# Attention scores in two 64-row halves of TensorE, with score and maxima jobs interleaved by head parity

## The diff under test

Each head gets 64 rows of its own, even heads the lower half and odd heads the upper: 48 of terms, then two of maxima. Q no longer holds zeros for the other head. A score or maxima matmul thus has 48 or 50 rows in one half of the array. The mask is split in two sets of 64 rows, added by two matmuls a job, the second only to the last 64 columns of each block. Jobs with several heads now hold heads of one parity. Score job k of head t and maxima job k of the head three behind (of the other parity) are issued alternately. GpSimd's selects cover 512 columns instead of 256, four for two pairs of heads instead of eight.

```diff
         hT = sb("hT", [P, 2, T])
         rope = sb("rope", [P, 4, T])
         parts = sb("parts", [P, 2, 3, T], BF16)
-        Qt = sb("Qt", [P, 2, 2, PAIRS, T], BF16)
+        Qt = sb("Qt", [P, 2, PAIRS, T], BF16)
         Kt = sb("Kt", [P, 2, PAIRS, T], BF16)
         V = sb("V", [P, 2, QT * H, 32])
-        nmx = sb("nmx", [P, 2, QT, 8])
+        nmx = sb("nmx", [P, 2, QT, 2, 4])
         mpart = sb("mpart", [P, 2, QT, MROWS, 8], BF16)
         mrow = sb("mrow", [2 * 8, T], BF16)
-        PT = sb("PT", [P, 4, 2, PTW])
+        PTf = sb("PT", [P, 8 * (W013 + 2 * P)])
+        PT = PTf[:, 0:8 * W013].rearrange("p (j h n) -> p j h n", j=4, h=2)
+        PT2 = PTf[:, 8 * W013:].rearrange("p (j h n) -> p j h n", j=4, h=2)
         Y = sb("Y", [P, 2, GROUPS, T])
         RB = sb("RB", [P, GROUPS, T])
         den = sb("den", [P, H * T // P])
...
                     wait(f"fill{hf}", 64 * b)
                 for hh in range(2):
                     js = slice(4 * hf, 4 * hf + 4)
+                    rows = slice(64 * hh, 64 * hh + TROWS)
                     src = [qk_scr[par, t, hh].rearrange("s (f j) t -> (s f) j t", j=PAIRS)[:, js] for t in range(2)]
-                    sp.dma_start(Qt[hh:TROWS:2, par, hh, js, :], src[0]).then_inc(s[f"fill{hf}"], 16)
-                    sp.dma_start(Kt[hh:TROWS:2, par, js, :], src[1]).then_inc(s[f"fill{hf}"], 16)
+                    sp.dma_start(Qt[rows, par, js, :], src[0]).then_inc(s[f"fill{hf}"], 16)
+                    sp.dma_start(Kt[rows, par, js, :], src[1]).then_inc(s[f"fill{hf}"], 16)
 
             def max_out(b, hf):
 
                 wait("mrow_sb", 2 * b + hf + 1)
                 if not isinstance(b, int) or b > 0:
-                    wait(f"m_in{hf}", 16 * b)
+                    wait(f"m_in{hf}", 32 * b)
                 sp.dma_start(m_scr[hf].rearrange("m hh j t -> (m hh j) t"), mrow[:, :]).then_inc(s["mrow_out"], 16)
 
             def max_rows(b, par, hf):
 
                 wait("mrow_out", 16 * (2 * b + hf + 1))
-                sp.dma_start(Qt[TROWS:TROWS + MROWS, par, :, 4 * hf:4 * hf + 4, :], m_scr[hf]).then_inc(s[f"m_in{hf}"], 16)
+                for hh in range(2):
+                    first = 64 * hh + TROWS
+                    sp.dma_start(Qt[first:first + MROWS, par, 4 * hf:4 * hf + 4, :], m_scr[hf, :, hh]).then_inc(s[f"m_in{hf}"], 16)
 
             def den_in(sl, par):
 
...
                     mm = pe.matmul(misc[:, P * a:P * a + P], hT[:, par, P * a:P * a + P], wv[:, :], start=True, stop=True)
                 mm.then_inc(s["v_ps"], 1)
 
-            def max_scores(b, par, h, some):
-
-                if h % 8 == 0:
+            def max_job(b, par, h, k):
+
+                if h % 8 == 0 and k == 0:
                     pe.wait_ge(s[f"fill{h // 8}"], 64 * b + 64)
-                first = [0, 2, 5, 7][h % 4] + JOBS4 * (h // 4)
-                jobs = [(3, [h]), (2, [h])]
-                if h % 2:
-                    jobs.append((1, [h - 1, h]))
-                if h % 4 == 3:
-                    jobs.append((0, [h - 3, h - 2, h - 1, h]))
-                for k, (qt, heads) in list(enumerate(jobs))[some]:
-                    n = first + k
-                    bank = S[:, EXP_BANKS + n % MAX_BANKS, :]
-                    last = n - MAX_BANKS if n >= MAX_BANKS else max(k for k in range(NJ) if k % MAX_BANKS == n) - NJ
-                    pe.wait_ge(s["job_free"], NJ * b + last + 1 + MAX_BANKS)
-                    w = P * (qt + 1)
-                    for e, g in enumerate(heads):
-                        pe.matmul(bank[:, e * w:e * w + w], Qt[0:TROWS, par, g % 2, g // 2, P * qt:P * qt + P],
-                                  Kt[0:TROWS, par, g // 2, 0:w], start=True, stop=False)
-                        mm = pe.matmul(bank[:, e * w + w - P:e * w + w], identb[:, :], causal[:, :], start=False, stop=True)
-                    mm.then_inc(s["job_ps"], 1)
+                n = NJ // 2 * (h // 8) + MAX_FIRST[h % 8] + k
+                qt, heads = ((3, 1), (2, 1), (1, 2), (0, 4))[k]
+                bank = S[:, EXP_BANKS + n % MAX_BANKS, :]
+                last = n - MAX_BANKS if n >= MAX_BANKS else max(k for k in range(NJ) if k % MAX_BANKS == n) - NJ
+                pe.wait_ge(s["job_free"], NJ * b + last + 1 + MAX_BANKS)
+                w = P * (qt + 1)
+                rows = slice(64 * (h % 2), 64 * (h % 2) + TROWS)
+                for e in range(heads):
+                    j = h // 2 - heads + 1 + e
+                    pe.matmul(bank[:, e * w:e * w + w], Qt[rows, par, j, P * qt:P * qt + P], Kt[rows, par, j, 0:w],
+                              start=(e == 0), stop=False)
+                half_rows = slice(64 * (h % 2), 64 * (h % 2) + 64)
+                ends = bank[:, 0:heads * w].rearrange("p (e n) -> p e n", e=heads)[:, :, w - P:w]
+                pe.matmul(ends, pick[half_rows, 0, :], causal[half_rows, 0:1, :].to_broadcast([64, heads, P]), start=False, stop=False)
+                pe.matmul(ends[:, :, 64:P], pick[half_rows, 1, :], causal[half_rows, 1:2, 64:P].to_broadcast([64, heads, 64]),
+                          start=False, stop=True).then_inc(s["job_ps"], 1)
 
             def turn_max(b, hf):
                 pe.wait_ge(s["msplit"], 4 * b + 2 * hf + 2)
...
                     mm = pe.transpose(rows[:, P * a:P * a + P], mpart[:, hf, a].rearrange("p m h -> p (m h)"), identb[:, :])
                 mm.then_inc(s["mT_ps"], 1)
 
-            def scores(b, par, h):
+            def score_job(b, par, h, k):
 
                 hh, j = h % 2, h // 2
-                if h % 8 == 0:
-                    pe.wait_ge(s[f"m_in{h // 8}"], 16 * b + 16)
-                K = TROWS + MROWS
-
-                def block(o, head, kt):
-                    return pe.matmul(o, Kt[0:K, par, j, P * kt:P * kt + P], Qt[0:K, par, head, j, P * kt:T], start=True, stop=True)
-
-                jobs = [[(hh, 0, 0)], [(hh, 1, 0), (hh, 3, KT_N[1])]]
-                if hh == 1:
-                    jobs.append([(0, 2, 0), (1, 2, KT_N[2])])
-                for k, blocks in enumerate(jobs):
-                    n = 5 * j + 2 * hh + k
-                    bank = S[:, n % EXP_BANKS, :]
-                    if n == 0:
-                        pe.wait_ge(s["score_free"], NX * b + 1)
-                    elif n >= EXP_BANKS:
-                        pe.wait_ge(s["score_free"], NX * b + n - EXP_BANKS + 2)
-                    for head, kt, col in blocks:
-                        mm = block(bank[:, col:col + KT_N[kt]], head, kt)
-                    mm.then_inc(s["score_ps"], 1)
+                if h % 8 == 0 and k == 0:
+                    pe.wait_ge(s[f"m_in{h // 8}"], 32 * b + 32)
+                rows = slice(64 * hh, 64 * hh + TROWS + MROWS)
+                n = 10 * (h // 4) + SCORE_FIRST[h % 4] + k
+                bank = S[:, n % EXP_BANKS, :]
+                if n == 0:
+                    pe.wait_ge(s["score_free"], NX * b + 1)
+                elif n >= EXP_BANKS:
+                    pe.wait_ge(s["score_free"], NX * b + n - EXP_BANKS + 2)
+                for jj, kt, col in (((j, 0, 0),), ((j, 1, 0), (j, 3, KT_N[1])), ((j - 1, 2, 0), (j, 2, KT_N[2])))[k]:
+                    mm = pe.matmul(bank[:, col:col + KT_N[kt]], Kt[rows, par, jj, P * kt:P * kt + P], Qt[rows, par, jj, P * kt:T],
+                                   start=True, stop=True)
+                mm.then_inc(s["score_ps"], 1)
 
             def values(b, par, g):
 
                 if g == 0:
                     pe.wait_ge(s["v_sb"], b + 1)
-                pe.wait_ge(s["masked"], 4 * PAIRS * b + 8 * g + 12)
+                pe.wait_ge(s["masked"], 4 * GROUPS * b + 4 * g + 8)
                 misc = take_bank(PV_BANK[g], "Y_sb", 4 * b + g + 3)
                 for kt in range(QT):
                     for q in range(4):
                         h = 4 * g + q
-                        mm = pe.matmul(misc[32 * q:32 * q + 32, P * kt:T], V[:, par, kt * H + h, :],
-                                       PT[:, (h // 2) % 4, h % 2, KT_COL[kt]:KT_COL[kt] + KT_N[kt]],
+                        probs = PT2[:, (h // 2) % 4, h % 2, :] if kt == 2 else PT[:, (h // 2) % 4, h % 2, KT_COL[kt]:KT_COL[kt] + KT_N[kt]]
+                        mm = pe.matmul(misc[32 * q:32 * q + 32, P * kt:T], V[:, par, kt * H + h, :], probs,
                                        start=(kt == 0), stop=(kt == QT - 1))
                 mm.then_inc(s["pv_ps"], 1)
 
...
                 project(1, 1, n)
             mod_rows(1)
             for h in range(H - LAG):
-                max_scores(0, 0, h, slice(None))
+                for k in range(MAX_COUNT[h % 8]):
+                    max_job(0, 0, h, k)
                 if h == 8:
                     mod_rows(2)
                 if h == 9:
...
 
                 held[ATT_BANK], held[PV_BANK[2]] = (s["x2_sb"], i + 1), (s["Y_sb"], GROUPS * i + 1)
                 for t in range(H):
-                    scores(i, par, t)
```

(89 more changed lines are left out.)

## The program it belongs to

```python
h = layernorm(x) * (1 + ca) + sa
q, k, v = split_heads(h @ Wq.T + bq), split_heads(h @ Wk.T + bk), split_heads(h @ Wv.T + bv)
q, k = rope(q), rope(k)
att = einsum('bhqd,bhkd->bhqk', q, k) / sqrt(8)
att = softmax(where(tril, att, -inf))
y = einsum('bhqk,bhkd->bhqd', att, v)
x = x + ga * (y @ Wo.T + bo)
# then: x + gb * layernorm(mixture_of_experts(layernorm(x) * (1 + cb) + sb))
```

## Where the time went without the edit

| | |
|---|---|
| Median of 3 runs | 734.91 us |
| The 3 runs | 734.88, 734.91, 738.62 us |
| Span of the profiled execution | 738.3 us |
| PE busy | 513.6 us (70%), 3745 matmuls |
| PE weight loads | 308.4 us (42%) |
| DVE busy | 455.3 us (62%) |
| ACT busy | 285.9 us (39%) |
| GpSimd busy | 412.0 us (56%) |

### Profiler output for the unedited kernel

The page is one execution under the profiler, slowest core; times in us unless marked ns, Lnnn a source line. Parts: engine busy times, 40 slices in busy tenths (PEclk is TensorE's granted clock), DMA queues, the critical chain, the costliest instruction groups (busy, mean ns, idle before and its releaser), DMA issues.

```text
span 738.3 us, 12924 instructions
## 1 busy us (share of the span) xinstructions
PE 513.6 (70%) x3745; PEld 308.4 (42%) x3745; DVE 455.3 (62%) x1211; ACT 285.9 (39%) x509; POOL 412.0 (56%) x512
## 2 busy tenths in 40 slices
PE   1648798998999979999899972300249878867200
PEld 1214355555555545545455431100126656656200
DVE  6669567877788877796767114577755544411147
ACT  1421545664665746666565740000003322222013
POOL 4480265374664746647555451590065888887744
PEclk9969989998999999999999995555559988898755
DMA  7076614425144251442510105000012344443354
GB/s 204 16 185 163 177 18 100 111 45 149 20 89 122 44 131 37 89 122 44 147 22 13 27 17 132 15 7 0 0 42 59 70 72 69 69 71 35 29 125 115
DMA packets 66973, 55.38 MB, mean 75 GB/s; under 512 B 13924, under 2 KB 61028, under 8 KB 66596
## 3 DMA queue, kind: packets, MB, share of 16 engines
q1 hardware_dynamic: 58472, 48.17, 25.9%
q0 software_dynamic: 8448, 6.49, 6.7%
HBM read 30.02 MB, written 24.62 MB: 74 GB/s over the span
## 4 chain that ended last, share of the span: by engine, by line
PE 45%; DVE 15%; issue 13%; POOL 11%; DMA 8%; SPq 4%; ACT 3%; DVEq 1%; POOLq 0%; ACTq 0%
PE S L511 9%; PE S L465 8%; PE S L486 8%; POOL acc_scr L1039 6%; PE S L520 5%; PE S L440 4%; PE S L467 3%; DVE rope L1345 2%; DVE nmx L1162 2%; POOL PT L1027 2%; DMA acc_scr<-PT,Qt 2%; PE S L678 1%; ACT PT L742 1%; DMA Kt<-qk_scr 1%; PE S L542 1%
## 5 line engine op out<-in xcount | busy, mean ns | idle before, releaser
L1162 DVE TENSOR_REDUCE nmx<-S 128x1 f32<-128x512 f32 (+3 forms) x352 | 205.8, 632 | 74.4 <-PE S L467 72.0
L742 ACT ACTIVATE PT<-S 128x512 f32<-128x512 f32 x320 | 169.1, 599 | 67.1 <-PE S L486 67.0
L908 POOL TENSOR_SCALAR_AFFINE_SELECT PT<-PT 128x256 f32<-128x256 f32 x256 | 94.9, 407 | 127.5 <-ACT PT L742 127.5
L465 PE MATMUL S<-Kt,Qt 96*128 96x512 bf16 (+3 forms) x512 | 129.3, 313 | 25.1 <-DVE nmx L1162 11.8
L486 PE MATMUL S<-Qt,Kt 98*128 98x512 bf16 (+3 forms) x512 | 95.3, 306 | 13.6 <-issue 7.0
L467 PE MATMUL S<-causal,identb 128*128 128x128 bf16 x512 | 99.9, 226 | 0.0
L1039 POOL DMA_INDIRECT acc_scr<-PT,Qt x48 | 76.1, 1585 | 19.2 <-issue 13.7
L1027 POOL DMA_INDIRECT PT<-h_scr,Qt x48 | 51.3, 1069 | 57.8 <-issue 51.0
L511 PE MATMUL S<-PT,V 128*32 128x512 f32 (+3 forms) x1056 | 80.2, 445 | 3.0 <-POOL PT L908 3.0
L465 PEld LDWEIGHTS S<-Kt,Qt 96*128 96x128 bf16 x512 | 51.4, 101 | 69.6 <-DVE nmx L1162 27.0
L486 PEld LDWEIGHTS S<-Qt,Kt 98*128 98x128 bf16 x512 | 43.4, 100 | 50.6 <-ACT PT L742 16.1
(11 more groups left out here) (177 smaller groups left out, 696.4 us busy)
## 6 DMA issues: line engine op xcount, KB each, us to landing
qk_scr<-parts SPq DMA_DIRECT2D x32, 192.0 KB, 2.8
Qt<-qk_scr SPq DMA_DIRECT2D x32, 192.0 KB, 3.2
Kt<-qk_scr SPq DMA_DIRECT2D x32, 192.0 KB, 3.6
qk_scr<-parts SPq DMA_DIRECT2D x32, 128.0 KB, 2.8
V<-in_w SPq DMA_DIRECT2D x16, 256.0 KB, 3.2
acc_scr<-RB SPq DMA_DIRECT2D x10, 256.0 KB, 3.6
RB<-rden_scr SPq DMA_DIRECT2D x36, 64.0 KB
h_scr<-h SPq DMA_DIRECT2D x9, 256.0 KB, 3.7
```

The lines of the kernel that those rows point to most:

```text
L465: pe.matmul(bank[:, e * w:e * w + w], Qt[0:TROWS, par, g % 2, g // 2, P * qt:P * qt + P], Kt[0:TROWS, par, g // 2, 0:w], start=True, stop= ...
L742: act.activation(o, bank if k < 2 else bank.rearrange("p (h n) -> p h n", h=2), ACT.Exp, scale=SCALE)\
L908: pool.affine_select(out=blocks, in_=blocks, compare_op=ALU.is_ge, fill=0.0, base=0, pattern=[[0, 2], [1, P]], channel_multiplier=-1).then ...
L1162: dve.tensor_reduce(nmx[:, hf, qt, o + 1 - heads:o + 1], S[:, EXP_BANKS + n % MAX_BANKS, 0:heads * w].rearrange("p (e n) -> p e n", e=head ...
```

## Timing with the edit

Run time went up by 3.9%.

The changed kernel takes 764.5 us (762.45 to 767.72) against 734.89 us before, measured together: a ratio of 1.0391, 95% interval 1.0355 to 1.0428. The profiled execution took 762.45 us with a span of 760.7 us.

What follows compares the result with a forecast made beforehand. The prediction took PE to bound the attention loop, at about 45.7 us a batch. Saving 5.7 us a batch over seven batches, less 2 us for transitions, gave 734.9 - 40 + 2 = 697 us, range 680 to 727.

Steps and rivals of the forecast that it cites:

- PE bounds the loop, at 41 to 43 busy of 45.7 us: Attention loop: PE is the limit, busy 41.5 and 43.4 us of two stretches, against DVE's 35.9 and 36.6.
- The halves run side by side: Score and maxima matmuls, attention loop: opposite halves overlap as quarters do; busier half carries 13.7 us a batch, not 20.5.
- 6.8 us of PE freed at the granted clock of 1.00, 5.7 us less a batch: Attention loop: overlap frees up to 6.8 us of PE; imperfect alternation leaves 40 us a batch, 40 us saved over seven.
- 2 us in all for transitions: Whole kernel: an allowance of 2 us for transitions, added back to the forecast time.
- Regrouped jobs, alternation and larger selects cost nothing: Attention loop: no separate cost was counted for these; ACT and GpSimd were said to have slack.
- The way to slower: halves that do not overlap, 749 us: Attention loop: without overlap, 4096 more mask columns cost 1.7 us a batch, 14 us in all; chance of slower 0.11.

## Afterwards

### Why the prediction was wrong

The main cause of the slowdown is TensorE's clock: in the attention loop it fell from 0.98 to 0.85 of full speed, and every microsecond at half clock costs about half a microsecond. From 110 to 410 us that is 2 x 0.15 x 300 = 90 us at half clock instead of 12, or 39 us lost; about 14 us of shorter work stands against it, seven batches of 2 us. The difference, 25 us, is near the measured 29.6. In the profiles, too, the loss lies in attention: from the first output projection to the last it took 345.7 us before and 372.8 us after. Adding 4608 columns of useless matmuls a batch raised the clock to 0.94 and made the changed kernel about 10 us faster, which shows that the clock was a cause.

- *PE bounds the loop, at 41 to 43 busy of 45.7 us.* Held. It is also why the clock counts in full there.
- *The halves run side by side.* Held: 512-column matmuls of the two halves start 0.01 us apart, and a part of a head step that took 0.93 us takes 0.66.
- *6.8 us of PE freed at the granted clock of 1.00, 5.7 us less a batch.* This step failed, in two places. The clock was taken as given, while it changed with what PE did: that is the larger part, 39 us by the sum above. And the work shrank by 2 us a batch only (about 43.2 us at full clock, the mean of five batches worked out from 0.5 us per us at half clock, where it was 45.2), 14 us in all where 40 had been forecast.
- *2 us in all for transitions.* Mis-sized. Each change between 64-row and 128-row matmuls costs about 0.1 us of array time. The trace shows it where the kernel before was cut to 48 rows: the mask starts 0.31 us behind a 512-column matmul, and at 72 rows, which need no such change, 0.22 us. In the changed kernel a visit to whole-array work between the 64-row jobs costs 0.24 us more than before (a pair of projection matmuls holds up the next score for 1.06 us instead of 0.91, and itself starts 0.09 us late). A batch has up to ten such visits by the code (projections, transposes, routing); value matmuls and the turning of the maxima kept their old gaps. That is an estimate of 2.4 us a batch, some 17 us in all, and most of what the work failed to shrink by.
- *Regrouped jobs, alternation and larger selects cost nothing.* Nearly: with whole-array rows put back and all of these kept, the kernel took 742.05 us, 0.8% over the kernel before (0.4 to 1.1%), though without two waits of 3.5 us that the kernel before has. In the presence of the halves the alternation is not harmless, though: with the old order of issue the changed kernel took 748.4 us in its one run, 16 us less, at a clock of 0.91.
- *The way to slower: halves that do not overlap, 749 us.* Not what happened, since they do. With both kinds of job put in the same half in most head steps, so that little overlapped, the kernel took 756.9 us, which is less than the 764.5 with the overlap.

Why the clock falls is settled in part.

- It needs the halves. The changed kernel with one 128-row mask matmul a job took 770.65 us at 0.91 with its 48 rows in halves, and 742.05 us at 0.98 with 96 rows put back. The waits do not explain it: they were 11.5 us in 300 with the halves and 19.0 us without.
- It is not waits alone. The 96-row kernel had PE waits of up to 1.4 us at 0.98, and the kernel before cut to 48 rows fell to 0.76 with 4.5 us of waits in 300.
- It is not the row count alone. The kernel before cut to 48 rows, with a 128-row mask matmul after each maxima matmul, had 0.76; the changed kernel with little overlap, also 48 rows but 64-row masks, had 0.93. The kernel before cut to 72 rows had 0.95.
- It does not simply follow the changes between 64 and 128 rows either. The changed kernel with 128-row masks has more of them and had 0.91, against 0.85.
- The overlap adds to it: 0.93 with little of it, 0.85 with all.

How much is due to half the rows and how much to the array standing empty at changes of mode stays open, since no run had one at full strength without the other. In the changed kernel, most falls of the clock come right behind waits for ACT, of about 0.46 and 1.34 us. The kernel with whole-array rows bears waits of 1.2 and 1.4 us with little loss of clock, so both the halves and the waits seem to be needed there; but one of the 0.46 us waits has no fall behind it, and that reading is argued, not shown.

### What to carry to other kernels

A granted clock read from a profile belongs to the kernel that it was read from: where a change makes matmuls use fewer rows, or PE run ahead of its consumers, price the loop at the lower clock as well before trusting the saving. Matmuls of half the array did overlap here, but every change to whole-array work and back cost about 0.1 us, so count these changes before the saving. And an alternation made for overlap should be tried against the plain order, since here the plain order was 16 us better in its one run.

### What the runs showed of the hardware

- With PE busy 98% and hardly a wait, the clock was 0.76 when 48-row matmuls alternated with 128-row masks, and a stretch of 10 us ran at 0.50 throughout.
- Added whole-array matmuls raised the clock from 0.85 to 0.94 and shortened the kernel by about 10 us.
- A change between 64-row and 128-row matmuls cost 0.1 us each way (0.31 instead of 0.22 us, 0.16 instead of 0.06 us). The weight load of 0.10 us then started with its matmul, where it otherwise started 0.21 us ahead.
- Fills of 31 term rows for each head, with 62 rows in place of 96, went with a batch of 90 us, though they moved fewer bytes: PE waited 19.4 us in 300 for them, and 39.8 us for DVE. With 24 rows PE did not wait for them, with 36 for 0.3 us. Why was not looked into.
